# Two rounding steps of a quantiser on ScalarE, and a product by GpSimd and a ScalarE copy, in an order made anew

## What was changed

VectorE no longer forms u: GpSimd's product into us (upool) comes first, and ScalarE copies it into the PSUM bank. GpSimd's next product then also waits for the copy. Both rounding steps, round4 and round5, go from VectorE to ScalarE as an Identity with the scale and a bias tile that holds the constant. The subtract-and-clip steps qx and q2 stay on VectorE. All numbers of AT are made anew; the number of steps is the same. The loads of the broadcast rows also wait for rate0.

```diff
 def scan_steps(s, c):
-    steps = [("u", s, c), ("upool", s, c)]
+    steps = [("upool", s, c), ("u", s, c)]
...
 AT = dict(
-    quant=[69, 91, 165, 176, 73, 121, 135, 146, 148, 155, 174, 197, 201, 202, 205, 233],
+    quant=[50, 99, 215, 259, 74, 121, 166, 179, 181, 197, 204, 205, 206, 207, 208, 273],
...
-        nhalf = sb("nhalf", [TT, J])
+        nhalf, magic = sb("nhalf", [TT, J]), sb("magic", [TT, 1])
...
                             sp.wait_ge(*done("brow", J * NR - 1))
+                            sp.wait_ge(*done("rate0"))
...
                         act.wait_ge(*done("exp", last_unit(s - 1, c)))
-                        act.wait_ge(*done("u", s - 1, c))
                         act.wait_ge(*done("upool", s - 1, c))
...
+                elif name == "u":
+                    s, c = key
+                    act.wait_ge(*done("upool", s, c))
+                    for w in emptied(name, s, c):
+                        act.wait_ge(*w)
+                    act.activation(bank[:, UBANK, 0:width(s)], us[:, 0:width(s)], ACT.Copy).then_inc(sems[name], 1)
...
+                elif name == "round4":
+                    g, p = key
+                    act.wait_ge(*done("scale4", g, p))
+                    for j in range(*PAIRS[p]):
+                        ins = act.activation(xb[:, j, :], xb[:, j, :], ACT.Identity, scale=one(QS, j, small_b), bias=magic[:, 0:1])
+                    ins.then_inc(sems[name], 1)
+                elif name == "round5":
+                    g, p = key
+                    act.wait_ge(*done("scale5", g, p))
+                    for j in range(*PAIRS[p]):
+                        ins = act.activation(y2[:, j, :], y2[:, j, :], ACT.Identity, scale=one(QS2, j, small_b), bias=magic[:, 0:1])
+                    ins.then_inc(sems[name], 1)
...
-                elif name == "u":
-                    s, c = key
-                    dve.wait_ge(*done("dtlast" if s % 2 else "soft", s, c))
-                    dve.wait_ge(*done("silu", s, c))
-                    for w in emptied(name, s, c):
-                        dve.wait_ge(*w)
-                    dve.tensor_tensor(bank[:, UBANK, 0:width(s)], dt[:, c, 0:width(s)], hh[:, s % 2, c, 0:width(s)], ALU.mult).then_inc(sems[name], 1)
...
-                elif name == "round4":
-                    g, p = key
-                    a, b = PAIRS[p]
-                    dve.wait_ge(*done("scale4", g, p))
-                    for j in range(a, b):
-                        ins = dve.tensor_scalar(xb[:, j, :], xb[:, j, :], one(QS, j, small_b), MAGIC, ALU.mult, ALU.add)
-                    ins.then_inc(sems[name], 1)
...
-                elif name == "round5":
-                    g, p = key
-                    a, b = PAIRS[p]
-                    dve.wait_ge(*done("scale5", g, p))
-                    for j in range(a, b):
-                        ins = dve.tensor_scalar(y2[:, j, :], y2[:, j, :], one(QS2, j, small_b), MAGIC, ALU.mult, ALU.add)
-                    ins.then_inc(sems[name], 1)
...
                 if name == "nhalf":
+                    pool.memset(magic[:], MAGIC)
                     pool.memset(nhalf[:], -0.5).then_inc(sems[name], 1)
...
                         pool.wait_ge(*done("pdbu", first_unit(s, c) - N + POOLED[-1]))
+                        pool.wait_ge(*done("u", *((s, c - 1) if c else (s - 1, IC - 1))))
                     pool.tensor_tensor(us[:, 0:width(s)], dt[:, c, 0:width(s)], hh[:, s % 2, c, 0:width(s)], ALU.mult).then_inc(sems[name], 1)
```

More of the change, by code:

```diff
@@ L170 @@
 AT = dict(
-    setup=[66, 3, 0, 1, 2, 6, 7, 8, 11, 13, 18, 14, 17, 19, 24, 31, 20, 32, 21, 30, 22, 27, 33, 23, 34, 28, 29, 36, 42, 45, 48, 43, 44, 46, 49, 52, 57, 47, 50, 59, 61, 53, 54, 60, 63, 55, 56, 62, 64, 58, 75, 65, 67, 68, 76, 70, 78, 80, 81, 82, 83, 84, 85, 96, 100, 87, 89, 92, 88, 94, 95, 106, 131, 102, 103, 110, 104, 111, 112, 130, 132, 105, 115, 122, 107, 116, 123, 133, 134, 113, 120, 127, 124, 126, 128, 142, 143, 125, 138, 139, 137, 140, 141, 144, 145, 217, 220, 253, 218, 229, 257],
@@ L195 @@
-    mixer1=[371, 381, 387, 406, 374, 386, 395, 452, 397, 401, 405, 468, 493, 507, 635, 510, 551, 575, 522, 587, 752, 656, 741, 801],
-    rows1=[698, 728, 729, 749, 759, 771, 804, 836],
-    gate1=[655, 676, 872, 930, 896, 936],
-    scan10=[701, 703, 695, 712, 721, 705, 724, 744, 753, 700, 719, 723, 710, 726, 745, 757, 699, 722, 732, 711, 736, 750, 760, 733, 739, 746, 748, 751, 761, 742, 740, 730, 754, 756, 773, 743, 762, 747, 763, 764, 785, 766, 768, 755, 770, 788, 790, 767, 775, 758, 777, 789, 806, 774, 776, 769, 778, 798, 811, 779, 780, 765, 783, 799, 816, 781, 782, 784, 787, 810, 817, 791, 792, 802, 809, 818, 835, 793, 794, 805, 822, 840, 852, 814, 823, 808, 825, 841, 853, 824, 827, 812, 829, 842, 856, 828, 830, 819, 837, 844, 857, 865, 1291, 1298],
@@ L199 @@
-    scan11=[821, 843, 832, 831, 826, 838, 845, 873, 846, 847, 839, 851, 855, 874, 858, 859, 862, 864, 882, 883, 861, 860, 854, 869, 889, 890, 867, 868, 866, 870, 895, 897, 877, 876, 880, 886, 898, 914, 878, 884, 887, 893, 910, 920, 885, 903, 888, 906, 921, 922, 900, 904, 894, 911, 933, 934, 902, 907, 899, 913, 935, 940, 908, 915, 912, 918, 955, 960, 916, 917, 919, 927, 956, 963, 925, 926, 924, 928, 957, 964, 931, 937, 929, 948, 965, 974, 943, 946, 954, 968, 987, 989, 944, 949, 952, 976, 988, 990, 998, 1299, 1306],
@@ L200 @@
-    scan12=[967, 958, 970, 950, 975, 978, 996, 1007, 972, 971, 977, 984, 1006, 1011, 973, 982, 980, 997, 1008, 1012, 985, 994, 986, 1001, 1009, 1013, 993, 1002, 999, 1004, 1010, 1015, 995, 1003, 1000, 1022, 1027, 1036, 1018, 1016, 1023, 1032, 1033, 1039, 1019, 1017, 1025, 1035, 1040, 1041, 1020, 1026, 1031, 1043, 1058, 1059, 1029, 1034, 1028, 1046, 1060, 1061, 1030, 1042, 1044, 1048, 1075, 1077, 1050, 1049, 1047, 1055, 1078, 1090, 1064, 1066, 1054, 1069, 1093, 1096, 1068, 1067, 1056, 1074, 1094, 1102, 1070, 1072, 1076, 1081, 1099, 1104, 1071, 1073, 1062, 1086, 1106, 1107, 1123, 1331, 1332],
@@ L201 @@
-    mixer2=[923, 932, 945, 961, 938, 942, 953, 962, 947, 951, 966, 969, 981, 983, 1087, 1014, 1052, 1037, 1053, 1089, 1110],
-    rows2=[1088, 1103, 1112, 1146, 1147, 1169, 1195, 1226],
-    gate2=[1365, 1393, 1424, 1456, 1516, 1530],
-    scan20=[1083, 1100, 1082, 1095, 1084, 1092, 1117, 1120, 1121, 1139, 1085, 1101, 1108, 1098, 1118, 1128, 1133, 1141, 1097, 1105, 1111, 1124, 1126, 1129, 1140, 1143, 1113, 1127, 1114, 1131, 1136, 1144, 1145, 1115, 1130, 1125, 1132, 1156, 1160, 1161, 1134, 1135, 1148, 1152, 1164, 1166, 1167, 1137, 1149, 1154, 1173, 1187, 1193, 1155, 1150, 1159, 1180, 1188, 1194, 1170, 1157, 1176, 1181, 1189, 1199, 1171, 1179, 1182, 1184, 1190, 1200, 1172, 1175, 1183, 1196, 1203, 1218, 1185, 1177, 1192, 1216, 1224, 1230, 1197, 1206, 1208, 1217, 1227, 1240, 1198, 1207, 1210, 1231, 1239, 1244, 1211, 1204, 1212, 1235, 1245, 1247, 1215, 1209, 1222, 1237, 1252, 1255, 1259, 1462],
@@ L205 @@
-    scan21=[1213, 1223, 1234, 1220, 1243, 1250, 1253, 1277, 1236, 1241, 1248, 1262, 1270, 1279, 1238, 1242, 1249, 1264, 1271, 1285, 1251, 1254, 1258, 1265, 1272, 1292, 1260, 1257, 1261, 1266, 1290, 1293, 1267, 1275, 1280, 1294, 1301, 1302, 1268, 1281, 1287, 1295, 1303, 1304, 1288, 1283, 1308, 1314, 1325, 1326, 1296, 1307, 1309, 1320, 1339, 1342, 1297, 1300, 1316, 1322, 1341, 1343, 1313, 1310, 1317, 1344, 1354, 1366, 1321, 1323, 1329, 1355, 1379, 1381, 1327, 1324, 1336, 1361, 1380, 1385, 1345, 1335, 1350, 1368, 1396, 1397, 1348, 1356, 1357, 1373, 1398, 1403, 1358, 1351, 1359, 1391, 1408, 1409, 1413, 1573],
@@ L206 @@
-    scan22=[1371, 1399, 1372, 1376, 1378, 1421, 1423, 1425, 1374, 1384, 1395, 1433, 1439, 1446, 1390, 1387, 1410, 1435, 1440, 1458, 1406, 1407, 1411, 1442, 1453, 1459, 1418, 1404, 1430, 1452, 1454, 1464, 1419, 1426, 1432, 1455, 1469, 1481, 1434, 1431, 1437, 1465, 1472, 1489, 1457, 1448, 1476, 1485, 1498, 1502, 1466, 1478, 1482, 1491, 1504, 1506, 1468, 1471, 1484, 1493, 1505, 1507, 1486, 1483, 1487, 1511, 1514, 1517, 1494, 1488, 1495, 1518, 1533, 1534, 1500, 1490, 1501, 1521, 1548, 1549, 1519, 1503, 1525, 1528, 1553, 1556, 1520, 1513, 1527, 1541, 1554, 1557, 1522, 1508, 1535, 1542, 1564, 1569, 1570, 1721],
@@ L207 @@
-    mixer3=[1364, 1369, 1370, 1392, 1389, 1394, 1427, 1443, 1417, 1420, 1429, 1444, 1445, 1451, 1531, 1463, 1467, 1470, 1572, 1649, 1659, 1642, 1688, 1747],
-    rows3=[1532, 1545, 1546, 1591, 1592, 1636, 1640, 1668],
-    gate3=[1718, 1796, 1885, 1886, 1903, 1910],
```

(45 more changed lines are left out.)

22 lines of the change are left out of this document (removed).

## The program it belongs to

```
# mixer: 384 channels, 16 states each
dA  = exp(A[None, :, None, :] * dt[:, :, :, None])
dBu = dt[:, :, :, None] * Bm[:, None, :, :] * h[:, :, :, None]      # u = dt * h
def step(state, xs):
    dA_t, dBu_t, C_t = xs
    state = dA_t * state + dBu_t
    return state, einsum('bin,bn->bi', state, C_t)
y = (scan(step) + h * D) * silu(gate)

# quantised layer: bitlinear twice, 192 -> 2*512 and 512 -> 192
def activation_quant(x):
    scale = 127.0 / max(max(abs(x), axis=-1), 1e-5)
    return clip(round(x * scale), -128, 127) / scale
def weight_quant(w):
    scale = 1.0 / max(mean(abs(w)), 1e-5)
    return clip(round(w * scale), -1, 1) / scale
def bitlinear(x, w, g):
    return einsum('bsd,od->bso', activation_quant(rmsnorm(x, g)), weight_quant(w))
up, gate = split(bitlinear(x, w_in, g_in)); out = bitlinear(silu(gate) * up, w_out, g_out)
```

## The kernel as it stood

| what | value |
|---|---|
| three timed runs | 516.14, 517.2, 541.08 us, median 517.2 us |
| the profiled execution's own time | 513.44 us |
| its span on the slowest core | 511.4 us (all cores 507.3 to 511.4 us) |
| PE busy | 427.3 us, 84% |
| DVE busy | 422.4 us, 83% |
| ACT busy | 333.8 us, 65% |
| POOL busy | 336.1 us, 66% |

### One profiled run, no edit

How to read it: one execution, slowest core, us unless ns; L and a number is a source line. 1 busy time by engine, 2 the same in 40 slices (tenths; PEclk the granted TensorE clock), 3 DMA queues, 4 the chain that set the end, 5 groups by cost and what they waited for, 6 DMA issues and landing times. The chain is left out here.

```text
span 511.4 us, 6914 instructions; the slowest of 8 cores (507.3 to 511.4 us)
## 1 busy us (share of the span) xinstructions
PE 427.3 (84%) x1941; PEld 294.7 (58%) x1941; DVE 422.4 (83%) x807; ACT 333.8 (65%) x716; POOL 336.1 (66%) x497
## 2 busy tenths in 40 slices
PE   2999999999999979998998997977677777767464
PEld 1899999779655646565555664643323434434333
DVE  0135644547999999999999999998999999999686
ACT  0225452567889778897969875568776977857261
POOL 0000032214577978999588788987787979978883
PEclk9999999999999999999999999897797689858956
DMA  7991110048800016810059500000870000000001
GB/s 206 264 226 40 56 54 1 1 116 236 310 1 1 5 54 137 209 34 1 1 155 256 170 2 1 0 1 16 234 169 17 1 1 13 1 2 13 20 0 47
DMA packets 18118, 39.28 MB, mean 77 GB/s; under 512 B 3633, under 2 KB 13521, under 8 KB 17986
## 3 DMA queue, kind: packets, MB, share of 16 engines
q1 hardware_dynamic: 16354, 38.65, 27.9%
q10 hardware_dynamic: 1728, 0.21, 0.5%
HBM read 37.45 MB, written 1.40 MB: 76 GB/s over the span
## 5 line engine op out<-in xcount | busy, mean ns | idle before, releaser
L1269 POOL TENSOR_TENSOR ssm_mem<-ssm_mem 128x448 f32<-128x448 f32 (+1 forms) x192 | 180.0, 954 | 38.0 <-ACT ssm_mem L889 24.5
L698 PE MATMUL bank<-ssm_mem,ident 128*128 128x448 f32 (+1 forms) x384 | 169.8, 559 | 33.5 <-POOL ssm_mem L1269 28.7
L1114 DVE TENSOR_TENSOR_SCAN ssm_mem<-bank,ssm_mem 128x452 f32<-128x452 f32 (+1 forms) x192 | 179.2, 960 | 1.9 <-ACT bank L883 1.8
L698 PEld LDWEIGHTS bank<-ssm_mem,ident 128*128 128x128 f32 x384 | 71.4, 209 | 98.4 <-POOL ssm_mem L1269 64.9
L883 ACT ACTIVATE bank<-ssm_mem,amat 128x448 f32<-128x448 f32 (+1 forms) x192 | 109.3, 581 | 21.8 <-DVE ssm_mem L1114 19.9
L1102 DVE TENSOR_TENSOR ssm_mem<-bank,ssm_mem 128x448 f32<-128x448 f32 (+1 forms) x156 | 81.5, 544 | 1.5 <-DMA ssm_mem<-rows_scratch 1.5
L1214 POOL TENSOR_TENSOR small<-small,nhalf 112x2 f32<-112x2 f32 (+1 forms) x24 | 18.1, 755 | 59.1 <-DVE small L1034 59.1
L1258 POOL TENSOR_TENSOR ssm_mem<-ssm_mem 128x448 f32<-128x448 f32 (+1 forms) x36 | 36.5, 1015 | 11.6 <-PE bank L698 9.5
L671 PE MATMUL bank<-xT,winp 96*128 96x448 f32 (+1 forms) x96 | 37.4, 516 | 5.6 <-DVE front_mem L1162 3.1
L883 ACT ACT_TABLE_LOAD x31 | 39.8, 1283 | 0.5
L642 PE MATMUL bank<-xT,wfi 96*128 96x224 f32 (+1 forms) x192 | 35.4, 334 | 2.9 <-ACT xT L816 2.9
(11 more groups left out here) (153 smaller groups left out, 729.7 us busy)
## 6 DMA issues: line engine op xcount, KB each, us to landing
ssm_mem<-rows_scratch SPq DMA_DIRECT2D x16, 896.0 KB, 11.3
ssm_mem<-rows_scratch SPq DMA_DIRECT2D x16, 672.0 KB, 6.5
front_mem<-in_xt SPq DMA_DIRECT2D x6, 672.0 KB, 7.3
out_tiles<-h SPq DMA_DIRECT2D x6, 168.0 KB, 2.1
ssm_mem<-in_q_in SPq DMA_DIRECT2D x1, 768.0 KB, 14.1
front_mem<-in_xt SPq DMA_DIRECT2D x2, 336.0 KB, 13.6
ssm_mem<-in_x0t SPq DMA_DIRECT2D x1, 588.0 KB, 6.5
wtok<-in_w_tok SPq DMA_DIRECT2D x1, 576.0 KB, 7.4
```

The lines of the kernel that those rows point to most:

```text
L698: pe.matmul(images(bank[:, YBANK, :], s), ident[:], carried(st[:, i % STBUF, :], s)[:, :, 1:], start=n == 0, stop=n == N - 1).then_inc(sem ...
L1114: dve.tensor_tensor_scan(st[:, i % STBUF, 0:n], bank[:, i % RATES, 0:n], st[:, i % STBUF, 0:n], 0.0, ALU.mult, ALU.add).then_inc(sems[name ...
L1269: pool.tensor_tensor(part, part, images(bc[:, 1, n, :], s), ALU.mult).then_inc(sems[name], 1)
```

## Expected

VectorE was taken to bound the scans from 110 to about 470 us; 30.3 us leave it, some 26 us count, and 60 to 65% of that, about 16 us, makes 501 us, between 489 and 513 us in 8 cases of 10.

## On the chip

The kernel now needs 3.5% less time.

The changed kernel takes 497.74 us (median of four runs, 496.89 to 498.97), the kernel before 517.1 us. One of the four runs of the kernel before, 541.08 us, fell in a slower state of the chip, and the ratio leaves it out: 0.9648, with a 95% interval of 0.9614 to 0.9682, faster by 3.5%, or 18 to 19 us. The other 4 to 5 us are not in them, as the profiled execution before, at 513.44 us, was faster than that kernel's timed runs.

A forecast was written before the change was run, and what follows sets the result against it.

The forecast's parts named there:

- VectorE bounds the stretch of the scans: From 110 to about 470 us, a chain of 192 scans waits for VectorE, busy 99.63 of 100 us from 200 us.
- About 1 us of each u is hold-up that goes with it: Product u on VectorE: 12 instructions of 1554 ns against dbu's 544 ns; about 1 us each leaves with u.
- 30.3 us leave VectorE, of which some 26 us count: Between 80 and 480 us: u 18.7, first rounding 8.3, second 3.3 us; about half the first rounding's may only move.
- Only 60 to 65% of that comes back: Scans: about 16 of 26 us gained; TensorE's sums allow only some 5 to 7 us from 200 to 300 us.
- the window that the forecast looked at: 200 to 300 us, where TensorE is busy for 92.45 of 100 us and 5 to 7 us can be gained.
- At the end of the kernel GpSimd's small operations stay: Kernel end: the chain runs through GpSimd's small operations, which stay, so not all of the 26 us comes back.
- ScalarE has room, and the order can set the copies early: Whole kernel: ScalarE's added copies and roundings fit its idle time; u waits for GpSimd at 12 places set early.
- the 7 and 15 to 18 us of the forecast: ScalarE's added work over the whole kernel: 12 copies at about 581 ns, 28 roundings at 535 ns or somewhat more.
- the way to the other side that the forecast named: ScalarE's queue delays exponentials and dbu waits for copies: 12 bubbles of 1 us, 522 us; slower given 0.08.
- The forecast gain of 16 us: Whole kernel: 60 to 65% of the 26 us taken off VectorE, making 501 us.

## Afterwards

### Why the prediction was right, and where its steps missed

The main cause of the measured 3.5% is that VectorE, which sets the pace of the scans, loses 21.9 us of busy time between the first and the last scan (340.54 to 318.68 us), and that the remade order lets the scans close up over it by 20.2 us. Neither half gave this alone. The new engines at the old places in the order took 515.25 us, a ratio to before of 0.9994; the new order with the old engines took 526.39 us, a ratio of 1.0226; together they took 497.74 us, a ratio of 0.9648.

- *VectorE bounds the stretch of the scans.* Right. From the first to the last scan the kernel before took 345.22 us with VectorE busy for 340.54, the changed one 325.01 us with 318.68. In the new order, giving VectorE u again cost 3.5 points of ratio, giving it the roundings again 2.7, and both 5.8.
- *About 1 us of each u is hold-up that goes with it.* Right for u itself, hold-up being the time for which an instruction stands behind GpSimd beyond its own work. With u back on VectorE the twelve products took 21.2 us, up to 7.17 us for one, and the kernel 514.8 us; with an instruction of the same size at the same place, but one SBUF operand instead of two, they took 6.7 us and the kernel 503.69 us. The hold-up is thus about two thirds of what u costs ((21.2 - 6.7) / 21.2), and it is uneven: half of the twelve took under 0.76 us. This fits the Trainium skill, page "SBUF — State Buffer", section "Who interferes with whom": a VectorE instruction with two SBUF inputs contends with a GpSimd instruction that reads SBUF, and one with at most one SBUF input, outside the two-port modes, does not. The trace agrees, with 1771 ns against 556 ns in the mean.
- *30.3 us leave VectorE, of which some 26 us count, since half of the first rounding's hold-up may move on.* Too large: VectorE's busy time between the first and the last scan fell by 21.9 us, so the term was mis-sized by 4 us. The 30.3 us were read from 80 to 480 us; between the first and the last scan lay 17.9 us of u, 7.7 us of the first rounding and 2.0 us of the second, 27.6 us. That hold-up of the first rounding moves on was right: the subtract-and-clip step behind it took 4.3 us with the roundings given back to VectorE and 8.1 us without. That some of u's moves on too had no term: the layer norms' small instructions on VectorE (112x2 at most) took 12.2 us with u given back to VectorE and 16.7 us without, and VectorE's busy time in the scans differed by 14.2 us between the two, not by u's 21.2. Between the first and the last scan they took 8.5 us before and 11.7 us after, which is 3.2 of the 5.7 us between 27.6 and 21.9. Why these small instructions take longer was not tested, and the rest of the 5.7 us was not taken apart.
- *Only 60 to 65% of that comes back, since TensorE's sums set the pace at 92.45 of 100 us.* This step failed. The scans closed up by 20.2 us of the 21.9 us, 92%. The first 128 scans, with the window that the forecast looked at, indeed gained nothing (218.90 us before, 220.44 after), but VectorE was still the fullest engine there (217.58 us busy, TensorE 204.73): the order had moved other work of VectorE ahead into this part, and the last 64 scans gave the time back (126.32 to 104.57 us). The share that one window can give was read as a limit for the whole stretch.
- *At the end of the kernel GpSimd's small operations stay.* Right. Behind the last scan VectorE lost 8.4 us of busy time (33.81 to 25.40), and the end became 0.6 us shorter (46.1 to 45.5).
- *ScalarE has room, and the order can set the copies early.* Half right. The copies cost 5.9 us and the roundings 17.5 us there, close to the 7 and 15 to 18 us of the forecast. But room in the mean was not enough. At the places of the old order VectorE waited 10.0 us for exponentials and 6.0 us for copies, against 0.7 and 1.3 us in the new order, and all of the gain was gone. That is the way to the other side that the forecast named, late exponentials and late copies; it was real, and the remade order is what kept it away. Only this one placing in the old order was tried, and roundings and copies not apart.
- *What was lost instead* is at the beginning, and the forecast had no term for it: on the slowest core the first scan starts at 126.69 us instead of 120.08 us, and in the median of the eight cores at 123.9 instead of 118.75 us. More of it comes with the order than with the engines: that median is 121.9 us with the new order and the old engines, and 120.25 us with the old order and the new engines. In the changed kernel TensorE waits for the input's tiles, 4.6 us on the slowest core, where it did not wait before (rows below). From 20.0 to 24.0 us it did nothing; its granted clock was then 0.50 of full speed from 24 to 28 us, the lower of its two levels (1.2 of 2.4 GHz), and 1.00 again from 32 us. On another core of the same execution the wait was 0.3 us, the clock 1.00 from 20 to 40 us, and the first scan started at 119.4 us. What makes the transfer late was not tested.
- *The sum.* The forecast gain of 16 us stands beside 14.2 us between the profiled executions and 18 to 19 us between the timed ones. It took too much time off VectorE, gave back too small a share of it and had no loss at the beginning. These errors worked against each other, so it is in part luck that 501 us came within 4 us of the measured time.

TensorE's matmuls on the input's tiles, on the slowest core up to 60 us, before and then after:

```profile
L595 PE MATMUL bank<-wtok,front_mem 128*112 128x192 f32 x72 | 12.7, 329 | 0.0
```
```profile
L596 PE MATMUL bank<-wtok,front_mem 128*112 128x192 f32 x72 | 14.7, 363 | 4.6 <-DMA front_mem<-in_xt 4.6
```

### What to carry to other kernels

Moving work off the engine that sets the pace paid nearly one for one here only where the receiving engine still handed over in time: look at the places in the receiving engine's queue, and not only at its free share, and make the order anew together with the move. Judge a move in the order that it needs: here the same move gave 3.5% in one order and nothing in the other. Measure the gain over the whole stretch, from its first to its last step: an order made anew can move it out of the window that one looks at. Where an instruction's mean is far above that of its twin with one operand in PSUM (here 1771 against 547 ns), exchange the operand to see what it costs without the waiting.

### What the runs showed of the hardware

A VectorE product of two SBUF operands was held not for one GpSimd instruction but through a whole series of them: 7.17 us, while GpSimd ran seven products without a gap from 313.09 to 319.81 us. The longest took 7.16 to 7.18 us on each of the eight cores. The Trainium skill, page "SBUF — State Buffer", section "Who interferes with whom", says of VectorE's two-port modes that whoever issues first, VectorE or GpSimd, has the shared pair of ports for its whole instruction, and that the other fully blocks. Carried over to this product, that would make a hold-up of about 1 us, an estimate from the length of one of these GpSimd products (2.06 us for two); the trace shows more, and the measured 7.17 us decides. The same spread is in the kernel before, where u took between 503 and 4324 ns. A VectorE instruction with one SBUF and one PSUM operand took 482 to 630 ns in all twelve places.
